# Squaring, casting and subtracting two chunks of pair sums at once, with the pair sums three slots ahead

## The chip, the cores and the metric

The kernel runs on one core of a Trainium2 chip. The metric is the device time of one execution in microseconds (us); the kernel before has a median of 965.59 us over three runs (965.12 to 968.3). The engines named here are PE (TensorE, matmuls), DVE (VectorE), ACT (ScalarE), POOL (GpSimd, which issues the gathers) and SP (which issues the other transfers). Each engine runs its own list of instructions strictly in order, and they meet only at semaphores.

## The reference, cut to what matters

```python
e = stack([tbl_f[ids[:, f]] for f in range(39)], axis=1)     # 2048 x 39 x 16
X0 = Xi = e
for W in (W0, W1):                                           # 39*39 x 128, then 39*128 x 128
    z = einsum('bmd,bnd->bdmn', X0, Xi)                      # all products of two fields
    z = z.reshape(B, 16, 39 * Xi.shape[1])
    Xi = einsum('bdp,po->bod', z, W)
    res.append(Xi)
z = sum(concatenate(res, axis=1), axis=-1)                   # 2048 x 256
h = concatenate([z, dense_ctx], axis=1)                      # 2048 x 272
h = maximum(h @ W_top1 + b_top1, 0)
h = maximum(h @ W_top2 + b_top2, 0)
y = h @ W_top3
```

## The kernel before

The batch of 2048 is cut into 16 tiles of 128 rows (`TILES`). A tile has four quarters (`QUARTERS`), each with 4 of the 16 embedding columns, that is 512 columns of batch and embedding together (`COLS`). A quarter has eight slots (`SLOTS`, the loop over `k`), and in every slot each engine has a fixed list of work, written in the `step` function of its block. That written order is the order of execution: nothing reorders it. Tiles 4 to 13 run in a loop of two tiles for each pass (`Fori`), the others are written out.

Layer 1 needs the products of all pairs of fields. The kernel forms them from squares of pair sums. PE transposes the embeddings of a quarter (`turn_x`), DVE copies them to `x3t` (`copy_x3t`), and `sum_pairs` multiplies `x3t` with a matrix of zeros and ones, so that each of 780 rows holds the sum of one pair of fields. The 780 rows are six chunks of 128 and a rest of 12 (`CHUNKS`, `REST`, seven fills). Each chunk goes this way: `sum_pairs` (PE) writes it into a PSUM bank of `zps`; `square` (ACT) squares it into `zf`; `high` (DVE) rounds `zf` to the matmul's format in `zh`; `low` (DVE) subtracts, so that `zl` holds what the rounding lost; `layer1` (PE) multiplies `zh` and `zl` with the weights, three matmuls for a chunk, and sums in `x1ps`. The layer 1 of a quarter runs one quarter later: in slot k of quarter i PE does chunk k-1 of quarter i-1.

Rings set who waits for whom. `zps` has four banks. `zf` holds four chunks. `zh` and `zl` hold eight chunks, so a chunk's place in `zh` is free only when the layer 1 of the chunk eight before it is done: for chunks 2 to 5 that is a chunk of the quarter before, which layer 1 is just working on. `high` therefore waits for the semaphore `x1_summed`, which `layer1` raises once per chunk.

Beside this, in the same slots, run the layer 2 of the tile before (`turn_x1`, `sum_g`, `layer2` on PE; casts to `x1` and copies to `gt` on ACT and DVE; `spread` on ACT), the dense layers of the tile before that (`top1` to `top3`), and the lookup of seven small tables for the tile after (`pick` on PE, which needs the one-hot matrix that `heat` makes on DVE).

Of the kernel before, what the change touches and what calls it, by code (L numbers as in the profile page):

```python
# [81 lines left out]
def dlrm_tower(nc, ids, ids_rows, dense_t, tables, pick_tables, select, select_t, w0_first, w0_second, w1, w_top1, b_top1, w_top2, b_top2, w_top3, y):  # L82
    with ExitStack() as ctx:
        def sb(name, shape, dt=F32):
            return ctx.enter_context(nc.sbuf_tensor(name, shape, dt))

        def bank(name):
            return ctx.enter_context(nc.psum_tensor(name, [P, 512], F32))
# [11 lines left out]
        x3t = [sb(f"x3t{k}", [PARTS * FIELDS, COLS], BF16) for k in range(2)]  # L100
        zf = [sb(f"zf{k}", [P, COLS]) for k in range(ZRING)]
        zh = sb("zh", [P, SRING, COLS], F32R)
# [57 lines left out]

        zps = [bank(f"zps{k}") for k in range(ZBANKS)]
        x1ps = bank("x1ps")
# [183 lines left out]
        def _(pe):  # L346
# [27 lines left out]
            def turn_x(t, q):  # L374

                pe.wait_ge(xlow_made, t + 1)
                for d in range(DQ):
                    src = xparts[:, q * DQ + d, :, :].rearrange("b k m -> b (k m)")
                    last = pe.transpose(zps[0][0:PARTS * FIELDS, d * (P // 2):(d + 1) * (P // 2)].bitcast(BF16),
                                        src, identb[:])  # L380
                last.then_inc(x_turned, 1)

            def sum_pairs(i, q, c):

                if c == 0:
                    pe.wait_ge(x3t_copied, i + 1)
                elif c < ZBANKS:
                    wait(pe, squared, FILLS * (i - 1) + c + 4)
                else:
                    pe.wait_ge(squared, FILLS * i + c - 2)  # L390
                rows = P if c < CHUNKS else 3 * RROWS
                pe.matmul(zps[ZBANK[c]][0:rows, :], sel[:, c * P:c * P + rows], x3t[q % 2][:],  # L392
                          start=True, stop=True).then_inc(s_summed, 1)

            def layer1(i, q, c):

                pe.wait_ge(low_made, FILLS * i + c + 1)
# [85 lines left out]
            def step(j, u):  # L483
                t = 2 * j + u
                for q in range(QUARTERS):
                    i = QUARTERS * t + q
                    for k in range(SLOTS):
                        if k < FILLS and live(j, u, 0):
                            sum_pairs(i, q, k)
                        if q == 0 and k in (1, 2) and live(j, u, -1):  # L490
                            pick(t + 1, k - 1)
                        if k == 3 and live(j, u, 0 if q < QUARTERS - 1 else -1):
                            wait(pe, squared, FILLS * i + 1)
# [23 lines left out]
            pick(0, 1)  # L517
            turn_x(0, 0)
            run(pe, step)

        @block.scalar
        def _(act):
# [30 lines left out]

            def square(i, q, c):
                act.wait_ge(s_summed, FILLS * i + c + 1)
                wait(act, low_made, FILLS * i + c + 1 - ZRING)
                rows = P if c < CHUNKS else 3 * RROWS
                act.activation(zf[(FILLS * q + c) % ZRING][0:rows, :], zps[ZBANK[c]][0:rows, :],  # L558
                               ACT.Square).then_inc(squared, 1)

            def step(j, u):
                t = 2 * j + u
                for q in range(QUARTERS):
                    i = QUARTERS * t + q
                    for k in range(SLOTS):
# [7 lines left out]
                        if q == 1 and k == 0 and live(j, u, 2):  # L573
                            act.wait_ge(r2_summed, t - 1)
                            act.copy(r2[:], mps[:, 0:P]).then_inc(r2_copied, 1)
                        if k < FILLS and live(j, u, 0):
                            square(i, q, k)
                        if q == 3 and live(j, u, 0):
# [37 lines left out]
            act.wait_ge(dense_w_split, 1)  # L616
            lay_out(0, 0)
            run(act, step)

        @block.vector  # L620
        def _(dve):
# [108 lines left out]
            def copy_x3t(i, q):  # L730
                dve.wait_ge(x_turned, i + 1)
                wait(dve, s_summed, FILLS * (i - 1))
                dve.tensor_copy(x3t[q % 2][:], zps[0][0:PARTS * FIELDS, 0:COLS // 2].bitcast(BF16)  # L733
                                ).then_inc(x3t_copied, 1)

            def high(i, q, c):
                dve.wait_ge(squared, FILLS * i + c + 1)
                src = zf[(FILLS * q + c) % ZRING]
                if c >= 2 and c < CHUNKS:
                    wait(dve, x1_summed, FILLS * (i - 1) + c - 1)  # L740
                elif c < 2:
                    wait(dve, x1_summed, FILLS * (i - 2) + c + 5)
                if c < CHUNKS:
                    dve.tensor_copy(zh[:, (CHUNKS * q + c) % SRING, :], src[:]).then_inc(high_made, 1)  # L744
                else:
                    wait(dve, x1_summed, FILLS * (i - 1))
                    dve.tensor_copy(zrest[q % 2][:], src[0:3 * RROWS, :]).then_inc(high_made, 1)

            def low(i, q, c):

                dve.wait_ge(high_made, FILLS * i + c + 1)
                src = zf[(FILLS * q + c) % ZRING]
                if c < CHUNKS:
                    k = (CHUNKS * q + c) % SRING
                    dve.tensor_tensor(zl[:, k, :], src[:], zh[:, k, :], ALU.subtract).then_inc(low_made, 1)  # L755
                else:
                    rows = slice(RROWS, 2 * RROWS)
                    dve.tensor_tensor(zrest[q % 2][rows, :], src[rows, :], zrest[q % 2][rows, :], ALU.subtract
                                      ).then_inc(low_made, 1)

# [7 lines left out]
            def step(j, u):  # L768
                t = 2 * j + u
                for q in range(QUARTERS):  # L770
                    i = QUARTERS * t + q
                    for k in range(SLOTS):
                        if (q, k) == (0, 0) and live(j, u, -1):
                            heat(t + 1)
                        if k < FILLS and live(j, u, 0):
# [49 lines left out]
            for part in range(PARTS):  # L825
                split_x(0, part)
            copy_x3t(0, 0)
            run(dve, step)


# [63 lines left out]
```

## Time and profile before

| | |
|---|---|
| median of three runs | 965.59 us |
| the profiled execution | 967.81 us, of which its span 966.1 us |
| PE busy | 824.7 us, 85% of the span |
| DVE busy | 731.0 us, 76% |
| ACT busy | 603.7 us, 62% |
| POOL busy | 567.0 us, 59% |
| chain that ended last | PE 51%, DVE 19%, issue 13%, ACT 7%, POOL 7% |

The span is the stretch between the first and the last instruction that the profile recorded. A busy share says how much of it an engine worked; it does not say whom the others wait for. The chain of the work that ended last follows each step back to what released it, and "issue" is time in it in which nothing that the profile shows was waited for. Matmuls overlap in the records, so the pace of PE is read from the distance between starts, not from the durations.

### The profile page before, as it was taken

How to read it: one execution, taken by the hardware profiler on the slowest of the kernel's cores; microseconds unless marked ns; L12 is line 12 of the kernel's file. 1: busy time of each engine (PE TensorE's matmuls, PEld its weight loads, DVE VectorE, ACT ScalarE, POOL GpSimd, SP SyncE). 2: the span in 40 equal slices, each digit the busy share in tenths (PEclk: the TensorE clock that was granted, in tenths of full speed). 3: DMA queues.
4: the chain of work that ended last, by engine and by line, in shares of the span. 5: the costliest groups of instructions: out<-in, count | busy, mean ns of one | idle time of the engine just before them, and what ended most of it. 6: DMA issues, size and time to landing. Idle time of an engine off the chain costs nothing.

```text
span 966.1 us, 16856 instructions
## 1 busy us (share of the span) xinstructions
PE 824.7 (85%) x5182; PEld 686.8 (71%) x5182; DVE 731.0 (76%) x1437; ACT 603.7 (62%) x1073; POOL 567.0 (59%) x554
## 2 busy tenths in 40 slices
PE   1153789999989997999979997998989999999997
PEld 1032567777878786777868776787877778788887
DVE  5174788889787877889767887878768897879741
ACT  0043758686767766685755867576666767677751
POOL 6777777777787877757474776737575571000000
PEclk9996799999999999999989999999989999999999
DMA  8110102011111102001010201101010110000000
GB/s 241 28 43 18 31 6 44 7 25 26 20 30 21 31 8 44 6 18 29 17 31 3 43 6 25 23 16 30 17 31 4 28 19 15 16 14 15 3 1 1
DMA packets 62647, 24.95 MB, mean 26 GB/s; under 512 B 45398, under 2 KB 58860, under 8 KB 62588
## 3 DMA queue, kind: packets, MB, share of 16 engines
q1 hardware_dynamic: 46204, 20.07, 8.1%
q0 software_dynamic: 16384, 4.23, 5.0%
q8 instruction: 21, 0.34, 0.1%
q14 instruction: 38, 0.31, 0.1%
HBM read 19.11 MB, written 5.15 MB: 25 GB/s over the span
## 4 chain that ended last, share of the span: by engine, by line
PE 51%; DVE 19%; issue 13%; ACT 7%; POOL 7%; DVEq 1%; DMA 1%; ACTq 0%; POOLq 0%
PE mps L451 7%; POOL emb L317 7%; PE x1ps L402 6%; PE zps L392 6%; PE x1ps L403 5%; PE x1ps L404 5%; PE gps L440 4%; DVE zl L755 4%; PE gps L441 4%; PE gps L442 4%; DVE x L788 3%; PE mps L472 3%; DVE zh L744 3%; DVE emb L712 3%; PE gps L370 3%
## 5 line engine op out<-in xcount | busy, mean ns | idle before, releaser
L341 POOL DMA_INDIRECT emb<-tbl_dram,ids_tile x448 | 490.0, 1094 | 135.4 <-issue 135.4
L558 ACT ACTIVATE zf<-zps 128x512 f32<-128x512 f32 (+1 forms) x448 | 265.7, 598 | 149.7 <-PE zps L392 141.2
L755 DVE TENSOR_TENSOR zl<-zf,zh 128x512 fp32r<-128x512 f32 x384 | 261.5, 681 | 0.0
L744 DVE CAST zh<-zf 128x512 fp32r<-128x512 f32 x384 | 172.1, 453 | 102.6 <-ACT zf L558 96.2
L402 PE MATMUL x1ps<-zh,w0h 128*128 128x512 f32 x384 | 213.6, 556 | 29.3 <-ACT x1t L571 24.5
L451 PEld LDWEIGHTS mps<-gt,w_sb 128*128 128x128 f32 x1248 | 183.5, 193 | 21.1 <-ACT gt L551 0.9
L451 PE MATMUL mps<-gt,w_sb 128*128 128x128 f32 x1248 | 184.8, 276 | 0.6 <-ACT gt L551 0.6
L392 PE MATMUL zps<-x3t,sel 117*128 117x512 bf16 (+1 forms) x448 | 172.5, 393 | 4.9 <-DVE x3t L733 4.9
L403 PE MATMUL x1ps<-zl,w0h 128*128 128x512 f32 x384 | 154.5, 402 | 0.0
L404 PE MATMUL x1ps<-zh,w0l 128*128 128x512 f32 x384 | 153.5, 400 | 0.0
L402 PEld LDWEIGHTS x1ps<-zh,w0h 128*128 128x128 f32 x384 | 76.2, 198 | 46.3 <-issue 39.6
L544 ACT ACTIVATE xdiag_high<-xd,mask 128x640 fp32r<-128x640 f32 x128 | 105.6, 825 | 0.0
L551 ACT COPY gt<-gps 128x320 f32<-128x320 f32 x128 | 55.9, 436 | 68.9 <-PE gps L442 68.8
L440 PE MATMUL gps<-xdiag_high,x 128*128 128x320 f32 x256 | 85.8, 335 | 6.0 <-DVE x L788 5.5
L404 PEld LDWEIGHTS x1ps<-zh,w0l 128*128 128x128 f32 x384 | 73.8, 192 | 16.6
L403 PEld LDWEIGHTS x1ps<-zl,w0h 128*128 128x128 f32 x384 | 75.1, 196 | 7.0
L441 PE MATMUL gps<-xdiag_low,x 128*128 128x320 f32 x256 | 79.1, 309 | 0.0
L442 PE MATMUL gps<-xdiag_high,x 128*128 128x320 f32 x256 | 78.8, 308 | 0.0
L317 POOL DMA_INDIRECT emb<-tbl_dram,ids_tile x64 | 67.0, 1046 | 19.5 <-issue 18.9
L765 DVE COPY gt<-gps 128x320 f32<-128x320 f32 x128 | 62.3, 487 | 20.7 <-PE gps L442 19.4
L571 ACT COPY x1t<-x1ps 128x512 f32<-128x512 f32 x64 | 67.1, 1049 | 5.7 <-PE x1ps L406 4.1
L586 ACT CAST x<-gps 128x512 fp32r<-128x512 f32 x64 | 37.5, 587 | 52.0 <-PE gps L419 52.0
(97 smaller groups left out, 1133.2 us busy)
## 6 DMA issues: line engine op xcount, KB each, us to landing
emb<-tbl_dram,ids_tile POOLq DMA_INDIRECT x512
xrows<-xr SPq DMA_DIRECT2D x16, 312.0 KB, 2.2
xd<-xrows SPq DMA_DIRECT2D x16, 312.0 KB
id_low<-low_rows SPq DMA_DIRECT2D x16, 224.0 KB, 3.6
wt<-w_top_dram SPq DMA_DIRECT2D x2, 512.0 KB
densef<-dense_t_dram SPq DMA_DIRECT2D x48, 8.0 KB
gt<-pick_tables_dram SPq DMA_DIRECT2D x1, 496.0 KB, 4.3
x1t<-w_first_dram SPq DMA_DIRECT2D x1, 384.0 KB, 5.2
```

The lines of the kernel that those rows point to most:

```text
L317: pool.indirect_dma_start(emb[u][:, f, :], None, tables[f], bass.IndirectOffsetOnAxis(ap=ids_tile[u][:, f:f + 1], axis=0)).then_inc(emb_in ...
L341: pool.indirect_dma_start(emb[u][:, f, :], None, tables[f], bass.IndirectOffsetOnAxis(ap=ids_tile[u][:, f:f + 1], axis=0)).then_inc(emb_in ...
L392: pe.matmul(zps[ZBANK[c]][0:rows, :], sel[:, c * P:c * P + rows], x3t[q % 2][:], start=True, stop=True).then_inc(s_summed, 1)
L402: pe.matmul(x1ps[:], w0h[:, c, :], zh[:, k, :], start=(c == 0), stop=False)
L403: pe.matmul(x1ps[:], w0h[:, c, :], zl[:, k, :], start=False, stop=False)
L404: pe.matmul(x1ps[:], w0l[:, c, :], zh[:, k, :], start=False, stop=False).then_inc(x1_summed, 1)
L440: pe.matmul(out, x1[:, 0, g, :], high, start=True, stop=False)
L441: pe.matmul(out, x1[:, 0, g, :], low, start=False, stop=False)
L451: last = pe.matmul(mps[:, 0:P], w1_sb[:, m, :], gt[:, m, :], start=(m == 0), stop=(m == FIELDS - 1))
L558: act.activation(zf[(FILLS * q + c) % ZRING][0:rows, :], zps[ZBANK[c]][0:rows, :], ACT.Square).then_inc(squared, 1)
L744: dve.tensor_copy(zh[:, (CHUNKS * q + c) % SRING, :], src[:]).then_inc(high_made, 1)
L755: dve.tensor_tensor(zl[:, k, :], src[:], zh[:, k, :], ALU.subtract).then_inc(low_made, 1)
```

## The change

`square`, `high` and `low` now work on two neighbouring chunks (a duo) at once, 1024 columns in one instruction: `zps` becomes one tensor of four banks, `zf` one tensor of four chunks, and the bank order `ZBANK` is changed so that the chunks of a duo lie in neighbouring banks. A quarter now has three duos and the rest, four squares where there were seven (`SQUARES`). The semaphores `squared`, `high_made` and `low_made` count in duos, and the waits on them are rewritten. In `sum_pairs` PE is `LEAD` = 3 slots further ahead: slots 0 to 3 hold fills 3 to 6, slot 4 none, and slots 5 to 7 hold fills 0 to 2 of the next quarter. ACT squares the first duo of the next quarter in slot 6, DVE rounds it in slot 7. The transposed embeddings are written to bank 3 (`XBANK`). `copy_x3t` stays in slot 4 of DVE.

```diff
-ZBANK = [0, 1, 2, 3, 1, 2, 3]
+ZBANK = [0, 1, 2, 3, 0, 1, 2]
+XBANK = 3
+LEAD = 3
+DUOS = CHUNKS // 2
+SQUARES = DUOS + 1
...
             def sum_pairs(i, q, c):
                 if c == 0:
                     pe.wait_ge(x3t_copied, i + 1)
-                elif c < ZBANKS:
-                    wait(pe, squared, FILLS * (i - 1) + c + 4)
-                else:
-                    pe.wait_ge(squared, FILLS * i + c - 2)
+                    wait(pe, squared, SQUARES * (i - 1) + 3)
+                elif c == 2:
+                    wait(pe, squared, SQUARES * i)
+                elif c == 4:
+                    pe.wait_ge(squared, SQUARES * i + 1)
+                elif c == CHUNKS:
+                    pe.wait_ge(squared, SQUARES * i + 2)
...
-                        if k < FILLS and live(j, u, 0):
-                            sum_pairs(i, q, k)
+                        if k < FILLS - LEAD and live(j, u, 0):
+                            sum_pairs(i, q, k + LEAD)
+                        if k >= SLOTS - LEAD and live(j, u, 0 if q < QUARTERS - 1 else -1):
+                            sum_pairs(i + 1, (q + 1) % QUARTERS, k + LEAD - SLOTS)
...
-            def high(i, q, c):
-                dve.wait_ge(squared, FILLS * i + c + 1)
-                src = zf[(FILLS * q + c) % ZRING]
-                if c >= 2 and c < CHUNKS:
-                    wait(dve, x1_summed, FILLS * (i - 1) + c - 1)
-                elif c < 2:
-                    wait(dve, x1_summed, FILLS * (i - 2) + c + 5)
+            def high(i, q, n):
+                dve.wait_ge(squared, SQUARES * i + n + 1)
+                c = 2 * n
+                if n < DUOS:
+                    wait(dve, x1_summed, FILLS * (i - 1) + 2 * n if n > 0 else FILLS * (i - 2) + CHUNKS)
+                    k = (CHUNKS * q + c) % SRING
+                    dve.tensor_copy(zh[:, k:k + 2, :], zf[:, c % ZRING:c % ZRING + 2, :]).then_inc(high_made, 1)
...
-                        if k < FILLS and live(j, u, 0):
-                            high(i, q, k)
-                        if k > 0 and live(j, u, 0):
-                            low(i, q, k - 1)
+                        if k in (1, 3, 5) and live(j, u, 0):
+                            high(i, q, k // 2 + 1)
+                        if k in (0, 2, 4) and live(j, u, 0):
+                            low(i, q, k // 2)
+                        if k == 5 and live(j, u, 0):
+                            low(i, q, DUOS)
+                        if k == 7 and live(j, u, 0 if q < QUARTERS - 1 else -1):
+                            high(i + 1, (q + 1) % QUARTERS, 0)
                         if k == 4 and live(j, u, 0 if q < QUARTERS - 1 else -1):
                             copy_x3t(i + 1, q + 1)
```

How the order moves on PE, in the last quarter of a tile, from slot 5 to the start of the next tile. Before (L392 is `sum_pairs`, L402 to L404 and L406 `layer1`, L451 `layer2`):

```order
L402 MATMUL x1ps<-zh,w0h 128x512 [waits low_made]
L403 MATMUL x1ps<-zl,w0h 128x512
L404 MATMUL x1ps<-zh,w0l 128x512
L451 MATMUL mps<-gt,w_sb 128x128 x2
L392 MATMUL zps<-x3t,sel 96x512 [waits squared]
L402 MATMUL x1ps<-zh,w0h 128x512 [waits low_made]
L403 MATMUL x1ps<-zl,w0h 128x512
L404 MATMUL x1ps<-zh,w0l 128x512
L451 MATMUL mps<-gt,w_sb 128x128 x2
L406 MATMUL x1ps<-zrest,w0restr 128x512 [waits low_made]
L451 MATMUL mps<-gt,w_sb 128x128 x2
L392 MATMUL zps<-x3t,sel 128x512 [waits x3t_copied]
```

The same place now, from slot 4 to slot 5 (L399 is `sum_pairs`, L409 to L411 `layer1`, L458 `layer2`):

```order
L409 MATMUL x1ps<-zh,w0h 128x512 [waits low_made]
L410 MATMUL x1ps<-zl,w0h 128x512
L411 MATMUL x1ps<-zh,w0l 128x512
L458 MATMUL mps<-gt,w_sb 128x128 x2
L399 MATMUL zps<-x3t,sel 128x512 [waits squared,x3t_copied]
L409 MATMUL x1ps<-zh,w0h 128x512 [waits low_made]
```

The first pair sum of the next quarter, with its wait for `x3t_copied`, stood behind the whole quarter's layer 1; it now stands directly behind the layer 1 of chunk 3 and one pair of `layer2` matmuls.

On DVE, in the last quarter of a tile around `copy_x3t` (slots 3 to 6). Before (L744 and L747 are `high`, L755 and L758 `low`, L733 `copy_x3t`):

```order
L744 CAST zh<-zf 128x512 [waits x1_summed,squared]
L755 TENSOR_TENSOR zl<-zf,zh 128x512 [waits high_made]
L733 COPY x3t<-zps 117x512 [waits s_summed,x_turned]
L744 CAST zh<-zf 128x512 [waits x1_summed,squared]
L755 TENSOR_TENSOR zl<-zf,zh 128x512 [waits high_made]
L747 CAST zrest<-zf 96x512 [waits x1_summed,squared]
L755 TENSOR_TENSOR zl<-zf,zh 128x512 [waits high_made]
L758 TENSOR_TENSOR zrest<-zf,zrest 32x512 [waits high_made]
```

Now (L763 and L766 are `high`, L774 and L778 `low`, L753 `copy_x3t`):

```order
L763 CAST zh<-zf 128x1024 [waits x1_summed,squared]
L774 TENSOR_TENSOR zl<-zf,zh 128x1024 [waits high_made]
L753 COPY x3t<-zps 117x512 [waits s_summed,x_turned]
L766 CAST zrest<-zf 96x512 [waits x1_summed,squared]
L778 TENSOR_TENSOR zrest<-zf,zrest 32x512 [waits high_made]
L763 CAST zh<-zf 128x1024 [waits x1_summed,squared]
```

Ahead of `copy_x3t` now stands the rounding of chunks 4 and 5 in one instruction, whose wait is for the layer 1 of chunks 2 and 3 of the quarter before, and the subtraction of both. The last row is the first duo of the next tile.

On DVE in the third quarter of a tile, slots 1 and 2, where `copy_g` copies a group of layer 2 out of PSUM. Before (L765 is `copy_g`):

```order
L744 CAST zh<-zf 128x512 [waits x1_summed,squared]
L755 TENSOR_TENSOR zl<-zf,zh 128x512 [waits high_made]
L765 COPY gt<-gps 128x40x8 [waits g_summed]
L744 CAST zh<-zf 128x512 [waits x1_summed,squared]
L755 TENSOR_TENSOR zl<-zf,zh 128x512 [waits high_made]
L765 COPY gt<-gps 128x40x8 [waits g_summed]
```

Now (L785 is `copy_g`):

```order
L774 TENSOR_TENSOR zl<-zf,zh 128x1024 [waits high_made]
L785 COPY gt<-gps 128x40x8 [waits g_summed]
L763 CAST zh<-zf 128x1024 [waits x1_summed,squared]
L785 COPY gt<-gps 128x40x8 [waits g_summed]
L774 TENSOR_TENSOR zl<-zf,zh 128x1024 [waits high_made]
```

The second of these copies, in slot 1, stands behind the rounding of chunks 2 and 3, which waits for the layer 1 of chunks 0 and 1 of the quarter before; before the change the rounding in that slot waited for none of that quarter.

## Rows read from the trace of the kernel before

**Rows 1.** The page: span, and busy time of each engine with its instructions.

```profile
span 966.1 us, 16856 instructions
PE 824.7 (85%) x5182; PEld 686.8 (71%) x5182; DVE 731.0 (76%) x1437; ACT 603.7 (62%) x1073; POOL 567.0 (59%) x554
```

**Rows 2.** What PE waited for in one tile: us in total, times, longest.

```profile
PE gps L370 <- DVE xrem L691: 1.6, 1, 1.6
PE x1ps L402 <- ACT x1t L571: 0.8, 1, 0.8
PE gps L419 <- DVE xdh L701: 0.5, 1, 0.5
PE gps L419 <- DVE x L788: 0.4, 1, 0.4
PE gps L440 <- DVE x L788: 0.4, 1, 0.4
```

**Rows 3.** PE in the last quarter: start, duration, line, tiles, count.

```profile
263.37 0.39 PE L404 MATMUL x1ps<-zh,w0l 128*128 128x512 f32 x1
263.60 0.60 PE L451 MATMUL mps<-gt,w_sb 128*128 128x128 f32 x4
264.04 0.38 PE L392 MATMUL zps<-x3t,sel 117*96 117x512 bf16 x1
```

**Rows 4.** A copy on DVE that waited for a matmul, and that matmul.

```profile
243.89 0.31 PE L442 MATMUL gps<-xdiag_high,x 128*128 128x320 f32 x1
244.23 0.49 DVE L765 COPY gt<-gps 128x320 f32<-128x320 f32 x1 [0.46 <-PE gps L442]
```

**Rows 5.** DVE without waits: rounding, subtraction and the copy to x3t.

```profile
222.26 0.43 DVE L744 CAST zh<-zf 128x512 fp32r<-128x512 f32 x1
222.60 0.69 DVE L755 TENSOR_TENSOR zl<-zf,zh 128x512 fp32r<-128x512 f32 x1
223.21 0.42 DVE L733 COPY x3t<-zps 117x512 bf16<-117x512 bf16 x1
```

**Rows 6.** Groups by line: busy us, mean ns of one, idle before them.

```profile
L558 ACT ACTIVATE zf<-zps 128x512 f32<-128x512 f32 (+1 forms) x448 | 265.7, 598 | 149.7 <-PE zps L392 141.2 <-DVE zl L755 4.3 <-DVE zrest L758 0.7
L799 DVE TENSOR_SCALAR xdiag_low<-xdl,mask 128x640 fp32r<-128x640 f32 x64 | 35.3, 555 | 0.1
L651 DVE TENSOR_TENSOR gt<-gt,picks_high 128x992 f32<-128x992 f32 x1 | 1.2, 1191 | 0.0
L649 DVE CAST picks_high<-gt 128x992 bf16<-128x992 f32 x1 | 0.7, 674 | 0.0
```

**Rows 7.** Start of the copy to xr, once for each tile, on the chain.

```profile
306.65 1.31 ACT xr L530
754.09 1.32 ACT xr L530
860.61 1.31 ACT xr L530
```

**Rows 8.** One turn of the loop: DVE, PE and ACT, and the instruction queue.

```profile
377.78 0.45 DVE L691 TENSOR_SCALAR xrem<-id_low,lane 128x896 bf16<-128x896 bf16 x1 [2.39 <-issue]
378.36 0.28 PE L370 MATMUL gps<-picks_high,xrem 128*128 128x128 bf16 x1 [4.08 <-DVE xrem L691]
374.54 0.58 ACT L558 ACTIVATE zf<-zps 128x512 f32<-128x512 f32 x1
q14 instruction: 2, 0.02, 1.1%
```

**Rows 9.** Three stretches: busy us (instructions) of each engine, TensorE clock, DMA.

```profile
108.50:115.30 6.80, 6.12 (x30) 4.41 (x31) 3.58 (x8) 2.63 (x4) 5.17 (x6) 0.50 0.46 90
213.60:267.00 53.40, 50.05 (x326) 41.97 (x323) 45.46 (x90) 37.91 (x69) 41.51 (x42) 1.00 0.14 24
374.70:485.80 111.10, 101.26 (x646) 85.25 (x646) 89.96 (x177) 75.23 (x135) 72.49 (x71) 0.98 0.13 21
```

**Rows 10.** The idle time of PE before the stretch at the lower clock.

```profile
109.19 0.29 PE L370 MATMUL gps<-picks_high,xrem 128*128 128x128 bf16 x1 [3.38 <-DVE xrem L691]
```

More of the change, by code:

```diff
@@ L100, in dlrm_tower @@
         x3t = [sb(f"x3t{k}", [PARTS * FIELDS, COLS], BF16) for k in range(2)]
-        zf = [sb(f"zf{k}", [P, COLS]) for k in range(ZRING)]
+        zf = sb("zf", [P, ZRING, COLS])
         zh = sb("zh", [P, SRING, COLS], F32R)
@@ L158, in dlrm_tower @@
         xrows = nc.dram_tensor("xrows", [TILES, P, D, FIELDS], F32, kind="Internal").ap()
-        zps = [bank(f"zps{k}") for k in range(ZBANKS)]
+        zps = ctx.enter_context(nc.psum_tensor("zps", [P, ZBANKS, COLS], F32))
         x1ps = bank("x1ps")
@@ L378, in turn_x @@
                     src = xparts[:, q * DQ + d, :, :].rearrange("b k m -> b (k m)")
-                    last = pe.transpose(zps[0][0:PARTS * FIELDS, d * (P // 2):(d + 1) * (P // 2)].bitcast(BF16),
+                    last = pe.transpose(zps[0:PARTS * FIELDS, XBANK, d * (P // 2):(d + 1) * (P // 2)].bitcast(BF16),
                                         src, identb[:])
@@ L386, in sum_pairs @@
                     pe.wait_ge(x3t_copied, i + 1)
-                elif c < ZBANKS:
-                    wait(pe, squared, FILLS * (i - 1) + c + 4)
-                else:
-                    pe.wait_ge(squared, FILLS * i + c - 2)
+                    wait(pe, squared, SQUARES * (i - 1) + 3)
[5 more added lines that the diff above has]
+                    pe.wait_ge(squared, SQUARES * i + 2)
                 rows = P if c < CHUNKS else 3 * RROWS
-                pe.matmul(zps[ZBANK[c]][0:rows, :], sel[:, c * P:c * P + rows], x3t[q % 2][:],
+                pe.matmul(zps[0:rows, ZBANK[c], :], sel[:, c * P:c * P + rows], x3t[q % 2][:],
                           start=True, stop=True).then_inc(s_summed, 1)
             def layer1(i, q, c):
-                pe.wait_ge(low_made, FILLS * i + c + 1)
+                pe.wait_ge(low_made, SQUARES * i + c // 2 + 1)
                 if c == 0:
@@ L492, in step @@
                         if k == 3 and live(j, u, 0 if q < QUARTERS - 1 else -1):
-                            wait(pe, squared, FILLS * i + 1)
+                            pe.wait_ge(squared, SQUARES * i + 2)
                             if q < QUARTERS - 1:
@@ L518, in _ @@
             turn_x(0, 0)
+            for c in range(LEAD):
+                sum_pairs(0, 0, c)
             run(pe, step)
@@ L552, in copy_g, with square @@
                          gps[g % 2][:, 0:GB * MX].rearrange("n (b m) -> n m b", b=GB)).then_inc(g_even, 1)
[L554 to L559, printed above, removed]
+            def square(i, q, n):
+                act.wait_ge(s_summed, FILLS * i + min(2 * n + 2, FILLS))
+                wait(act, low_made, SQUARES * i + n - 1)
+                if n < DUOS:
+                    c = 2 * n
+                    act.activation(zf[:, c % ZRING:c % ZRING + 2, :].rearrange("p c n -> p (c n)"),
+                                   zps[:, ZBANK[c]:ZBANK[c] + 2, :].rearrange("p c n -> p (c n)"),
+                                   ACT.Square).then_inc(squared, 1)
+                else:
+                    act.activation(zf[0:3 * RROWS, CHUNKS % ZRING, :], zps[0:3 * RROWS, ZBANK[CHUNKS], :],
+                                   ACT.Square).then_inc(squared, 1)
             def step(j, u):
@@ L575, in step @@
                             act.copy(r2[:], mps[:, 0:P]).then_inc(r2_copied, 1)
-                        if k < FILLS and live(j, u, 0):
-                            square(i, q, k)
+                        if k in (0, 2, 4) and live(j, u, 0):
+                            square(i, q, k // 2 + 1)
+                        if k == 6 and live(j, u, 0 if q < QUARTERS - 1 else -1):
+                            square(i + 1, (q + 1) % QUARTERS, 0)
                         if q == 3 and live(j, u, 0):
@@ L617, in _ @@
             lay_out(0, 0)
+            square(0, 0, 0)
             run(act, step)
@@ L745, in high, with low @@
                 else:
                     wait(dve, x1_summed, FILLS * (i - 1))
[L747 to L753, printed above, removed]
+                    dve.tensor_copy(zrest[q % 2][:], zf[0:3 * RROWS, CHUNKS % ZRING, :]).then_inc(high_made, 1)
+            def low(i, q, n):
+                dve.wait_ge(high_made, SQUARES * i + n + 1)
+                c = 2 * n
+                if n < DUOS:
@@ L827, in _ @@
             copy_x3t(0, 0)
+            high(0, 0, 0)
             run(dve, step)
```

15 lines of the change are left out of this document (8 added, 7 removed).

## The prediction, as it was written before the run

> **What bounds the kernel now.** I read the page's busy times first. PE is busy 824.7 us of 966.1, DVE 731.0, ACT 603.7 and POOL 567.0 [rows 1]. PE is the nearest to full, so the question for the whole argument is how long PE stands idle in each tile, and on whom it waits.
>
> The list of waits, cut to one tile of 53.5 us, answers that: 1.6 us for the one-hot matrix of `heat`, 0.8 for `x1t`, and 0.5, 0.4 and 0.4 in the layer 2 of the second quarter, 3.7 us in all [rows 2]. The rest of a tile is matmuls at PE's own pace. The reader is to see that no wait for a pair sum, a square or a subtraction is among them: the path that this change shortens is hidden already.
>
> The third view is the chain, for the period of two tiles. From one `xr` copy to the same copy two tiles later it is 860.61 - 754.09 = 106.5 us without a turn of the loop; from 306.65 to 754.09 lie four such pairs with one turn each, 447.4 us or 111.9 a pair [rows 7]. So each turn costs 5.35 us and the four cost 21.4. The timeline at a turn shows where: DVE stands idle 2.39 us under "issue" before `heat`, PE therefore 4.08 us instead of 1.6 [rows 2, 8], and the clock of TensorE, 1.00 in a stretch of one tile without a turn, is 0.98 on average over a pair with one [rows 9]. ACT passes its turn in the same pass: its first square stands at 374.54, long before PE goes on [rows 8].
>
> **The wide operations.** The change takes away 3 of 7 squares, and 3 of 6 roundings and subtractions of full chunks, in each of 64 quarters. That looks like many fixed costs saved, but little is. DVE without waits starts a rounding, the subtraction 0.34 us behind it and the next operation 0.61 us behind that: 0.95 a chunk, 1.90 for two [rows 5]. For 1024 columns I take 0.70 and 1.22 us from the rows of 992 columns (674 and 1191 ns) [rows 6]. Each overlaps the next by 0.08 us (222.60 + 0.69 - 223.21) [rows 5]: 1.76 a duo, or 1.87 where a subtraction follows its own rounding at once. So DVE saves 0.03 to 0.14 us a duo, 6 to 27 us in 192 duos, on an engine that PE does not wait for by its load. I count it at nothing. The square of 1024 columns lies between one and two of 598 ns [rows 6]; I take 1.0. ACT has 149.7 us of idle time before its squares, so that is hidden too, except in the chain to `heat` below.
>
> **What the three slots of lead add.** PE's first pair sum of the next quarter now stands at the start of slot 5, with its wait for `x3t_copied`. `copy_x3t` on DVE is still behind the subtraction of slot 4, and this behind the rounding of chunks 4 and 5. That rounding waits until the layer 1 of chunks 2 and 3 of the quarter before is done, since it overwrites their places in `zh`; and chunk 3 is what PE multiplies in slot 4 itself. So the work is now serial: PE's slot 4, rounding, subtraction, copy, PE's slot 5. Everything on PE is queued behind that pair sum, and DVE cannot run ahead.
>
> Its price in the last quarter, counted from the start of PE's next instruction after the layer 1 of chunk 3. That layer 1 ends 0.16 us later (263.37 + 0.39 - 263.60) [rows 3], and DVE starts 0.03 after a matmul's end (243.89 + 0.31, 244.23) [rows 4]: 0.19. Rounding 0.70, 0.03 to the subtraction (same latency), subtraction 1.22, less 0.08 overlap, copy 0.42 [rows 5, 6], 0.03 back to PE. The sum is 2.51. PE has 0.44 us of `layer2` to do meanwhile (263.60 to 264.04) [rows 3], and the modelled end of its last matmul covers 0.16 more. The profile will show 1.9 us of idle time. In the second and third quarter one more DVE operation and one more piece of PE work lie between, which I let cancel: 1.9 each. In the first quarter the `xdiag_low` multiplication of 0.56 us [rows 6] comes between on DVE alone: 2.3. From the second quarter of the batch on there are 62 such copies, 15 of them in first quarters: 47 x 1.9 + 15 x 2.3 = 124 us. The bounds of one wait: 1.7 if a wide rounding costs no more than a narrow one (0.43) [rows 5], 2.3 if wide operations cost as much as two.
>
> A second, smaller wait of this kind: in slot 1 of the third quarter a `gt` copy stands behind the rounding of chunks 2 and 3, which now waits for layer 1 of chunk 1, in PE's slot 2, and PE wants the copied bank in that same slot. That is 0.19 + 0.70 - 0.08 + 0.49 + 0.03 = 1.33 us [rows 4, 6] from which part of a layer 2 group is to be taken; between 0 and 1.3, I take 0.7. Over 15 tiles 10.5 us.
>
> **What goes.** With PE later by 2 us in each quarter, while ACT and DVE have nothing more to do, the waits of 0.8, 0.5, 0.4 and 0.4 us should be gone: 2.1 x 15 = 31.5 us. The wait for `heat` stays in part: ahead of it are now the wide square and the wide rounding of the next duo (0.4 and 0.3 us longer), but the rest's subtraction and one chunk's (0.68 each) are done earlier. Between 0 and 1.6 I take 0.7: 0.9 x 15 = 13.5 us less.
>
> The loop's turn: DVE had 177 and ACT 135 recorded instructions in a pass [rows 9]. The change takes 48 from DVE, 129 are left, fewer than ACT has now, and ACT passes its turn without the stop. In the 5 us at DVE's turn two packets of the instruction queue, 0.02 MB, are moved [rows 8]. I expect the stop to go: 21.4 us less.
>
> The Trainium skill (Runtime: NRT & Kernel Launch, section Instruction fetch mechanics) says that an engine keeps only a small part of its program at hand, and that a taken branch to a part no longer there must fetch it first. The trace agrees, with 2.39 us and two fetched packets on DVE's turn; by that rule a DVE loop shorter than ACT's turns freely, by the row alone it might not.
>
> At full clock that makes 124 + 10.5 - 31.5 - 13.5 - 21.4 = 68 us more.
>
> **The clock.** A wait of 1.6 us leaves TensorE at its upper level (2.4 GHz), clock 1.00 [rows 2, 9]. After 3.38 us it ran at the lower one (1.2 GHz), 0.50 in the stretch behind it [rows 9, 10]. The new waits of 1.9 to 2.3 us lie between; no row shows such a one. If none lowers the clock it costs nothing, if all do, 62 times the price of a fall. That price I take from a loop's turn: 5.35 us less the longer wait (4.1 - 1.6) leaves 2.85. A mean of 2.0 us lies 0.4 of 1.8 us on the way from 1.6 to 3.38, so I let 22% of the waits lower it: 14 x 2.85 = 39 us.
>
> The profiled execution took 967.8 us, 2.2 above the median. 967.8 + 68 + 39 = 1075; against the median 1073.
>
> **Rivals.** First, the waits land as said but the clock holds: 1073 - 39 = 1034. For it: the waits are nearer to 1.6 than to 3.4. Against: four of them in a tile.
>
> Second, the clock falls after half of them or more: 31 x 2.85 = 88 in place of 39, 1122. Each fall lengthens PE's slots, not DVE's chain, so it does not feed itself.
>
> Third, DVE's stop at the turn stays although its loop is shorter: 21 us more, 1094. It would be seen as 2.4 us of "issue" before `heat`.
>
> Fourth, the kernel is not slower. The place is the wait for `x3t_copied` in slot 5: if PE had enough work behind the layer 1 of chunk 3, it would cost nothing, and what goes, 66 us, would be left: about 900. It decides from 0.9 us a wait: (66.4 - 10.5) / 62. For it: all other waits of PE do shrink. Against: PE has 0.44 us there, and the order puts the copy behind a rounding that PE itself releases in slot 4. A late DVE makes it longer, not shorter.
>
> **How the numbers follow.** The forecast 1073 has a chance of 0.52 (its own range 1045 to 1105), clock holds 0.20, falls more often 0.14, the stop stays 0.08, not slower 0.06. Without the last, all is slower by far more than 0.3%, which is about what a measurement of this kernel can tell from no change. So faster 0.05, same 0.01, slower 0.94. The range reaches from below the case without falls, with narrower waits (62 x 0.3 = 19 us less), to the case with many: 1015 to 1120.
>
> **What would show it.** Right, step by step: PE's matmul of `sum_pairs` idle behind DVE's `x3t`, some 60 times, about 2 us each, 120 us in all; the rounding of 1024 columns near 0.70 us and started just behind the layer 1's last matmul; the waits for `x1t` and in layer 2 mostly gone; no "issue" before `heat`; the clock below 1.00 in all thirds of the span. Wrong: a total below 60 us on `x3t` would break the main term; a clock of 1.00 throughout the second one; waits near 3 us would say that DVE has more in that chain than I counted.

## The result, and the profile after

The changed kernel takes 1086.45 us (median of 4 runs, 1077.53 to 1091.25) against 966.5 us before (4 runs): a ratio of 1.123, 95% interval 1.115 to 1.131. It is slower by 120 us; 1073 was predicted, 107 us slower. The profiled execution took 1087.41 us, its span is 1085.6.

The page of the changed kernel: span and busy times, TensorE's clock in 40 slices of the span (in tenths of full speed; 9 is 90% or more), and the instruction queue of DVE's and the other engines' programs. They answer to [rows 1].

```profile
span 1085.6 us, 15605 instructions
PE 871.6 (80%) x5182; PEld 717.9 (66%) x5182; DVE 696.6 (64%) x1053; ACT 574.5 (53%) x881; POOL 581.6 (54%) x554
PEclk9987799999999989989999999999999898998999
q14 instruction: 15, 0.12, 0.0%
```

The span is 119.5 us longer. PE is idle 1085.6 - 871.6 = 214.0 us instead of 966.1 - 824.7 = 141.4, and busy 46.9 us longer with the same 5182 matmuls. So 72.6 us are waiting, and 46.9 us go with a lower clock: from 100 to 850 us it is 0.93 on average, against 0.98 in the kernel before. DVE and ACT have less to do than before; neither is the bound.

What PE waited for in the whole span (total, times, longest), the view of [rows 2]. 11.1 us of the third row belong to the start of the program.

```profile
PE zps L399 <- DVE x3t L753: 116.9, 64, 3.2
PE gps L447 <- DVE gt L785: 23.6, 30, 1.2
PE gps L374 <- DVE xrem L711: 16.1, 11, 11.1
PE x1ps L409 <- ACT x1t L588: 4.7, 16, 0.8
PE gps L426 <- DVE x L812: 0.8, 2, 0.5
```

PE waits for the copy to `x3t` in every quarter; the kernel before has three such waits in its whole span, 4.9 us in all, within the first 100 us. The waits of [rows 2] for `x1t` and in layer 2 have nearly gone; `heat` (the `xrem` row) costs little.

One such wait, in a last quarter. The timeline's rows are start, duration, engine, line, operation, and in brackets the idle time ahead and who ended it; compare [rows 3 to 5].

```profile
474.99 0.39 PE L411 MATMUL x1ps<-zh,w0l 128*128 128x512 f32 x1
475.22 0.61 PE L458 MATMUL mps<-gt,w_sb 128*128 128x128 f32 x4
475.42 0.69 DVE L763 CAST zh<-zf 128x1024 fp32r<-128x1024 f32 x1 [1.04 <-PE x1ps L411]
476.15 1.23 DVE L774 TENSOR_TENSOR zl<-zf,zh 128x1024 fp32r<-128x1024 f32 x1
477.29 0.42 DVE L753 COPY x3t<-zps 117x512 bf16<-117x512 bf16 x1
477.84 0.39 PE L399 MATMUL zps<-x3t,sel 117*128 117x512 bf16 x1 [2.01 <-DVE x3t L753]
```

Read it downwards: the last matmul of layer 1, chunk 3, ends at 475.38. The rounding, which had been waiting for it, starts 0.04 us later, subtraction and copy follow, and PE goes on 2.62 us after its own `layer2` began. PE releases DVE, and DVE then holds PE.

The Trainium skill (Perfetto Trace Analysis, section Tensor Engine Instruction) says that DVE and ACT keep strictly to the order of their instructions. The trace agrees: the copy, whose data were turned a slot earlier, starts at 477.29, behind the subtraction.

The wide operations themselves, in the groups by line (busy us, mean ns of one, idle before them), the view of [rows 6]:

```profile
L571 ACT ACTIVATE zf<-zps 128x1024 f32<-128x1024 f32 x192 | 197.2, 1028 | 185.2 <-PE zps L399 177.9
L763 DVE CAST zh<-zf 128x1024 fp32r<-128x1024 f32 x192 | 136.8, 713 | 239.0 <-PE x1ps L411 229.7
L774 DVE TENSOR_TENSOR zl<-zf,zh 128x1024 fp32r<-128x1024 f32 x192 | 233.7, 1217 | 1.4
```

0.70, 1.22 and 1.0 us were predicted. The 229.7 us in the middle row are the other half of the story: the rounding waits for layer 1.

### The profile page after: what moved, and what is told of

Read it like the earlier page. It is cut to its first block, busy times and chain, and to the rows that moved or that the text cites. A ratio compares the mean times of both kernels' runs of the same rounds, so it can differ in the third digit from the quotient of the medians.

```text
span 1085.6 us, 15605 instructions
## 1 busy us (share of the span) xinstructions
PE 871.6 (80%) x5182; PEld 717.9 (66%) x5182; DVE 696.6 (64%) x1053; ACT 574.5 (53%) x881; POOL 581.6 (54%) x554
## 4 chain that ended last, share of the span: by engine, by line
PE 67%; DVE 11%; issue 10%; POOL 6%; ACT 4%; DVEq 1%; DMA 1%; ACTq 0%; POOLq 0%
PE mps L458 10%; PE x1ps L409 9%; PE zps L399 9%; PE x1ps L411 8%; PE x1ps L410 8%; POOL emb L321 6%; DVE zl L774 4%; PE gps L447 4%; PE gps L448 3%; PE gps L449 3%; DVE zh L763 3%; PE mps L479 3%; DVE x3t L753 2%; PE gps L426 2%; PE gps L374 2%
## 5 line engine op out<-in xcount | busy, mean ns | idle before, releaser
L345 POOL DMA_INDIRECT emb<-tbl_dram,ids_tile x448 | 505.4, 1128 | 135.8 <-issue 135.8
L571 ACT ACTIVATE zf<-zps 128x1024 f32<-128x1024 f32 x192 | 197.2, 1028 | 185.2 <-PE zps L399 177.9
L763 DVE CAST zh<-zf 128x1024 fp32r<-128x1024 f32 x192 | 136.8, 713 | 239.0 <-PE x1ps L411 229.7
L399 PE MATMUL zps<-x3t,sel 117*128 117x512 bf16 (+1 forms) x448 | 183.7, 419 | 125.0 <-DVE x3t L753 116.9
L774 DVE TENSOR_TENSOR zl<-zf,zh 128x1024 fp32r<-128x1024 f32 x192 | 233.7, 1217 | 1.4
L409 PE MATMUL x1ps<-zh,w0h 128*128 128x512 f32 x384 | 218.8, 570 | 5.0 <-ACT x1t L588 4.7
L458 PEld LDWEIGHTS mps<-gt,w_sb 128*128 128x128 f32 x1248 | 195.2, 204 | 25.5 <-ACT gt L562 0.9
L458 PE MATMUL mps<-gt,w_sb 128*128 128x128 f32 x1248 | 194.2, 286 | 0.6 <-ACT gt L562 0.6
L410 PE MATMUL x1ps<-zl,w0h 128*128 128x512 f32 x384 | 164.5, 429 | 0.0
L411 PE MATMUL x1ps<-zh,w0l 128*128 128x512 f32 x384 | 163.2, 425 | 0.0
L399 PEld LDWEIGHTS zps<-x3t,sel 117*128 117x128 bf16 (+1 forms) x448 | 48.0, 108 | 163.0 <-issue 95.4
L785 DVE COPY gt<-gps 128x320 f32<-128x320 f32 x128 | 62.4, 487 | 72.0 <-PE gps L449 70.0
L447 PE MATMUL gps<-xdiag_high,x 128*128 128x320 f32 x256 | 87.6, 342 | 24.2 <-DVE gt L785 23.6
L409 PEld LDWEIGHTS x1ps<-zh,w0h 128*128 128x128 f32 x384 | 80.4, 209 | 19.7 <-issue 16.8
L411 PEld LDWEIGHTS x1ps<-zh,w0l 128*128 128x128 f32 x384 | 79.9, 208 | 18.9
```

What stands on the lines that cost most here:

```text
L345: pool.indirect_dma_start(emb[u][:, f, :], None, tables[f], bass.IndirectOffsetOnAxis(ap=ids_tile[u][:, f:f + 1], axis=0)).then_inc(emb_in ...
L399: pe.matmul(zps[0:rows, ZBANK[c], :], sel[:, c * P:c * P + rows], x3t[q % 2][:], start=True, stop=True).then_inc(s_summed, 1)
L447: pe.matmul(out, x1[:, 0, g, :], high, start=True, stop=False)
L458: last = pe.matmul(mps[:, 0:P], w1_sb[:, m, :], gt[:, m, :], start=(m == 0), stop=(m == FIELDS - 1))
L571: act.activation(zf[:, c % ZRING:c % ZRING + 2, :].rearrange("p c n -> p (c n)"), zps[:, ZBANK[c]:ZBANK[c] + 2, :].rearrange("p c n -> p ( ...
L763: dve.tensor_copy(zh[:, k:k + 2, :], zf[:, c % ZRING:c % ZRING + 2, :]).then_inc(high_made, 1)
```

## The experiments

Nine kernels ran. "Before" took 967.1 to 967.4 us beside them. A ratio under 1 is faster than the kernel before. All versions with wide operations turn their loop without the stop of [rows 8]; this alone is worth 20 us, as the run with DVE's loop moved shows. Against that run, at 947.1 us, the changed kernel is 139 us slower.

| kernel | us | against before | PE's waits for x3t, us |
|---|---|---|---|
| changed kernel | 1086.5 | 1.123 | 116.9 |
| copy one slot earlier | 962.9 | 0.996 (0.994 to 0.997) | 4.7 |
| pair sums one slot later | 993.4 | 1.028 (1.026 to 1.030) | 41.4 |
| filler matmuls | 1053.7 | 1.091 (1.089 to 1.092) | 30.1 |
| wide operations, no lead | 966.7 | 1.000 (0.999 to 1.001) | 44.9 |
| lead, one-chunk operations | 1004.2 | 1.037 (1.035 to 1.039) | 73.6 |
| the same, copy one slot earlier | 985.2 | 1.019 (1.016 to 1.021) | 1.7 |
| before, DVE's loop moved | 947.1 | 0.979 (0.977 to 0.981) | 6.0 |
| copy earlier, roundings last | 946.0 | 0.978 (0.976 to 0.979) | 8.5 |
| the same, heat earlier | 936.7 | 0.968 (0.967 to 0.970) | 10.0 |

**The copy one slot earlier.** On DVE `copy_x3t` moves from slot 4 to the front of slot 3, ahead of the rounding of chunks 4 and 5:

```
+  if k == 3 and live(j, u, 0 if q < QUARTERS - 1 else -1):
+      copy_x3t(i + 1, q + 1)
   if k in (1, 3, 5) and live(j, u, 0):
       high(i, q, k // 2 + 1)
...
-  if k == 4 and live(j, u, 0 if q < QUARTERS - 1 else -1):
-      copy_x3t(i + 1, q + 1)
```

> The changed kernel with copy_x3t one slot earlier on DVE, ahead of the wide rounding of chunks 4 and 5 instead of behind its subtraction. Theory (the wait of PE for x3t is made by the place of the copy behind a rounding that PE itself releases): the 116.9 us of waits for x3t fall under 20 us, no wait of 2 us in the quarters is left, the clock is near 1.00 again, and about 76 us that the low clock cost come back too: 1087 - 117 - 76 = 894 us, between 880 and 930. Rival 1 (the wide operations are too slow a chain for three slots of lead, wherever the copy stands): the idle time turns up behind the squares, the roundings or the subtractions instead, and the time stays above 1000 us. Rival 2 (the copy goes, but the clock had nothing to do with the waits): about 970 us.

962.9 us, 124 less. Waits of PE in this kernel (two more rows of it behind), and DVE's wait for layer 1:

```profile
PE zps L399 <- DVE x3t L753: 4.7, 6, 2.0
PE gps L447 <- DVE gt L785: 23.4, 30, 0.8
PE x1ps L409 <- ACT x1t L588: 10.9, 18, 1.3
PE gps L426 <- DVE x L812: 8.4, 15, 0.6
DVE zh L763 <- PE x1ps L411: 122.7, 78, 3.5
```

The same slot of the last quarter in its timeline:

```profile
428.61 0.42 DVE L753 COPY x3t<-zps 117x512 bf16<-117x512 bf16 x1
429.73 0.69 DVE L763 CAST zh<-zf 128x1024 fp32r<-128x1024 f32 x1 [0.71 <-PE x1ps L411]
429.98 0.38 PE L399 MATMUL zps<-x3t,sel 117*128 117x512 bf16 x1
```

The rounding still waits for layer 1, 122.7 us in all; but the copy is done before it, and PE's pair sum follows without a gap. That shows the cause: not the rounding's wait, but what stood behind it. The amount fell short of the expected 894 us. PE's busy time is 822.0 us, 49.6 less, so the clock did come back, and 112 us of waits for `x3t` went; but idle time fell only by 214.0 - 139.4 = 74.6 us. Some 38 us came back elsewhere: 9 for squares, nearly all in the first 100 us of the program, and about 29 in the rows for `x1t`, `x`, `xdh` and `heat`. The late PE had hidden these waits, and an early one shows them again. Most of the rest of the shortfall is the clock, which gave 49.6 us where 76 were expected.

**Pair sums one slot later.** PE's sums of chunks 0 and 1 of the next quarter both in slot 6, so that the layer 1 of chunk 4 lies ahead of the wait:

```
-  if k >= SLOTS - LEAD and live(j, u, 0 if q < QUARTERS - 1 else -1):
-      sum_pairs(i + 1, (q + 1) % QUARTERS, k + LEAD - SLOTS)
+  if k == 6 and live(j, u, 0 if q < QUARTERS - 1 else -1):
+      for c in range(2):
+          sum_pairs(i + 1, (q + 1) % QUARTERS, c)
+  if k == 7 and live(j, u, 0 if q < QUARTERS - 1 else -1):
+      sum_pairs(i + 1, (q + 1) % QUARTERS, 2)
```

> The changed kernel, with PE's pair sums of the next quarter's chunks 0 and 1 both in slot 6 in place of slots 5 and 6; DVE's order is untouched, so the copy is still behind the rounding that PE releases. PE now has the layer 1 of chunk 4 (three matmuls, about 1.2 us) in front of its wait. Theory (the price of a wait is the chain of 2.5 us less what PE has to do behind the layer 1 of chunk 3): the waits for x3t fall from 1.83 to about 0.6 us each, 37 us in all, too short to lower the clock, and the time is about 1087 - 80 - 76 = 930 us, between 900 and 970. Rival (DVE's chain shifts with PE, since it is late by its own load): the waits stay near 1.8 us and the time above 1050 us.

993.4 us, 93 less, where about 156 were expected.

```profile
PE zps L399 <- DVE x3t L756: 41.4, 34, 2.5
PE gps L447 <- DVE x L815: 11.3, 15, 1.3
```

About 1.2 us of work took 1.1 to 1.2 us off the waits in last and first quarters (from 150 us on 0.87 is left where 2.01 was, and 1.20 to 1.36 where 2.35 to 2.50 were); in second and third quarters none is left there. So a wait is the chain less what PE has to do meanwhile, and the rival (DVE late by itself) is out. The total is short for the reasons above. Of the 75.5 us of waits that went, 23 came back, 11.3 of them for `x` and 8 for `heat`; and PE's busy time fell by 42 us (871.6 to 829.3), where 76 were expected of the clock, although the clock is at 0.99 from 100 to 850 us.

**Filler matmuls.** Seven matmuls whose result is overwritten, ahead of PE's wait; the chain on DVE is untouched:

```
   if c == 0:
-      pe.wait_ge(x3t_copied, i + 1)
       wait(pe, squared, SQUARES * (i - 1) + 3)
+      if not isinstance(i, int) or i > 0:
+          for _ in range(FILLERS):    # 7
+              pe.matmul(zps[:, ZBANK[0], :], sel[:, 0:P], x3t[1 - q % 2][:], start=True, stop=True)
+      pe.wait_ge(x3t_copied, i + 1)
```

> The changed kernel, with seven matmuls that compute nothing of use ahead of PE's wait for x3t, about 1.5 us of work at the upper clock where PE was idle for 1.83 us. The chain on DVE stays as it is. It measures the clock's share alone. Theory (each wait also lowers the clock about every second time, and that costs some 76 us in all beside the waits): the granted clock is near 1.00, the idle time on x3t falls to about 0.3 us each, and the time is 1087 - 76 = 1011 us, between 1000 and 1040. Rival (the low clock falls into time that PE would wait anyway): the clock is near 1.00 but the time stays within 1070 to 1090 us.

1053.7 us. One window, the stretch from 100 to 850 us (busy us of PE, PEld, DVE, ACT and POOL with their instructions, then TensorE's clock and DMA), first of the changed kernel:

```profile
100.00:850.00 750.00, 635.85 (x3777) 525.57 (x3776) 512.40 (x768) 427.17 (x653) 475.51 (x442) 0.93 0.11 19
```

and of the kernel with fillers:

```profile
100.00:850.00 750.00, 692.38 (x4297) 545.36 (x4296) 534.89 (x801) 445.66 (x678) 512.62 (x462) 1.00 0.11 20
```

The fillers in the groups by line:

```profile
L394 PE MATMUL zps<-x3t,sel 117*128 117x512 bf16 x441 | 106.4, 381 | 1.2 <-ACT zf L575 1.2
```

and what is left of the wait:

```profile
PE zps L403 <- DVE x3t L757: 30.1, 48, 1.6
```

The clock is at 1.00 in place of 0.93, so the idle time is what lowered it. PE's busy time without the fillers is 910.5 - 106.4 = 804 us, 67 less than in the changed kernel. The time fell by only 33 us because the fillers were no clean fit: they take 106.4 us and fill 116.9 - 30.1 = 87. 67 less those 19 and some 13 us of other idle time that grew gives the 35 us between the two spans. So the clock's price is about 50 us by the earlier copy and up to 67 by this run. The expected 1011 us had put the clock at 76 and left out the 19 and the 13.

**Wide operations without the lead.** `LEAD = 0`, the squares in slots 1, 3, 5 and 6, the roundings in 2, 4, 6 and 7, the subtractions in 3, 5 and 7, the transposes in slot 5 and the copy at the front of DVE's slot 6:

```
-LEAD = 3
+LEAD = 0
...
+  if k == 6 and live(j, u, 0 if q < QUARTERS - 1 else -1):
+      copy_x3t(i + 1, q + 1)
+  if k in (2, 4, 6, 7) and live(j, u, 0):
+      high(i, q, (k - 1) // 2)
```

> The wide operations alone: pair sums in slots 0 to 6 as before (no lead), squares, roundings and subtractions of 1024 columns as in the changed kernel, copy_x3t ahead of the rounding of chunks 4 and 5. Theory (the wide operations cost nothing on PE's path and end the stop at the loop's turn; all the loss is the lead's): no wait of PE of 1 us or more for x3t, no idle time under issue ahead of heat, 967 - 21 = 946 us, between 930 and 965. Rival (operations twice as long make each handover later, so that wide operations lose by themselves): PE waits for x3t or squares in each quarter, 62 times 1 us or more, and the time is above 1000 us.

966.7 us, the time of before to 0.1%: neither the gain nor the loss.

```profile
PE gps L374 <- DVE xrem L708: 49.5, 15, 13.4
PE zps L399 <- DVE x3t L750: 44.9, 18, 19.7
```

Without the start of the program `heat` costs (49.5 - 13.4) / 14 = 2.6 us in every tile, where [rows 2] show 1.6 away from a turn, and the copy (44.9 - 19.7) / 17 = 1.5 us. The stop at the turn is gone (15 instruction packets, as in the changed kernel), but the longer handovers take the gain again. So the wide operations alone are neutral only because they end the stop; against the 947.1 us of the run with DVE's loop moved they lose 20. The loss of 120 us needs the lead.

**The lead alone.** On the kernel before: `LEAD`, `ZBANK` and `XBANK` as in the change, squares three slots ahead, operations of one chunk; the copy stays in slot 4:

```
+  if k < FILLS - LEAD and live(j, u, 0):
+      square(i, q, k + LEAD)
+  if k >= SLOTS - LEAD and live(j, u, 0 if q < QUARTERS - 1 else -1):
+      square(i + 1, (q + 1) % QUARTERS, k + LEAD - SLOTS)
```

> The lead alone, on the kernel before: pair sums and squares of one chunk each, three slots further ahead, chunk 0 and its subtraction on DVE one slot ahead of where they were, the roundings of chunks 2 to 6 and copy_x3t in their old slots. The copy now stands behind the rounding of chunk 4, which waits for the layer 1 of chunk 2, one PE slot earlier than chunk 3. Theory (it takes the lead and the two-chunk rounding together: only the rounding of chunks 4 and 5 as one waits for chunk 3): the waits for x3t stay under 40 us, the stop at the loop's turn stays, and the time is 950 to 985 us. Rival (the lead by itself makes PE wait for the copy): waits for x3t above 80 us and a time above 1030 us.

1004.2 us: between the two, and my theory missed.

```profile
PE zps L394 <- DVE x3t L743: 73.6, 51, 3.4
ACT zf L564 <- DVE zl L765: 119.2, 111, 2.0
DVE zh L754 <- PE x1ps L406: 18.3, 22, 2.0
```

The lead by itself makes PE wait for the copy, at 73.6 us. The rounding hardly waits for layer 1 here (18.3 us instead of 229.7), so it is another chain. In one last quarter DVE works without a wait from 429.55 us to the copy at 438.24, for which PE then waits 1.87 us: DVE comes to the copy late through the work in front of it, while ACT waits for subtractions to free `zf`. Together with the wide operations the same lead costs 120 us, alone, with the stop at the turn still there, 37. What both have in common is the copy's place behind work of its own slot. The next run tests that.

**The lead alone, copy one slot earlier.** The same move as in the first experiment:

```
-  if k == 4 and live(j, u, 0 if q < QUARTERS - 1 else -1):
+  if k == 3 and live(j, u, 0 if q < QUARTERS - 1 else -1):
       copy_x3t(i + 1, q + 1)
```

> The lead alone with operations of one chunk, and copy_x3t one slot earlier on DVE, ahead of the rounding of chunk 3 instead of behind the subtraction in slot 4. In the lead alone the waits for x3t came to 73.6 us although DVE waited only 18.3 us for layer 1 there. Theory (what makes PE wait is the copy's place in DVE's order behind work that comes after PE's slots; the two-chunk rounding only lengthens it): the waits for x3t fall under 15 us and the time is 1004 - 59 - 8 for the clock = 937 us, between 925 and 960, with the stop at the loop's turn still there. Rival (with one-chunk operations DVE's order is full and DVE itself is late, whatever comes first): the idle time moves to layer 1 or the squares, the time stays above 980 us.

985.2 us: the waits for `x3t` went, as said, but only 19 of the expected 67 us came.

```profile
PE zps L394 <- DVE x3t L743: 1.7, 3, 0.7
PE gps L372 <- DVE xrem L701: 46.6, 15, 14.1
PE gps L442 <- DVE x L804: 14.3, 20, 0.9
ACT zf L564 <- DVE zl L765: 208.2, 173, 3.1
```

The wait moved: `heat` rose from 22.8 to 46.6 us, `x` by 21 us, and ACT now waits 208.2 us for subtractions. With one-chunk operations the lead couples ACT to DVE through the four places of `zf`. So the copy's place explains the waits for `x3t`, but not the 18 us that this kernel still loses. Which of DVE's instructions sets that pace was not tried.

**Before, with DVE's loop moved.** 84 waits that are satisfied already (42 instructions) ahead of the loop; in the loop nothing changes:

```
+  for _ in range(84):
+      dve.wait_ge(ident_made, 2)
   heat(0)
```

> The kernel before, with 84 waits on DVE that are long satisfied (42 instructions) ahead of its loop, so that the loop of 370 instructions begins further on in its program; nothing in the loop changes. Theory (the stop of 2.4 to 3 us at the turn comes from fetching, and the loop as it lay touched one block of instructions more than DVE keeps; moved on to the start of a block it fits): no idle time under issue ahead of heat, every pair of tiles takes 107 us, and the time is 967 - 20 = 947 us. Rival (the stop comes from the length of the loop or the branch itself, wherever it lies): 967 us as before.

947.1 us, as expected. The timeline at the turn of [rows 8]:

```profile
373.40 0.45 DVE L691 TENSOR_SCALAR xrem<-id_low,lane 128x896 bf16<-128x896 bf16 x1
373.98 0.23 PE L370 MATMUL gps<-picks_high,xrem 128*128 128x128 bf16 x1 [1.60 <-DVE xrem L691]
```

and the instruction queue:

```profile
q14 instruction: 19, 0.16, 0.1%
```

No "issue" ahead of `heat`, and PE waits the 1.60 us of any tile where [rows 8] show 4.08. The queue fetched 19 packets; the page of before has 38. The trace has 370 instructions of DVE from one turn to the next in both kernels. They turn without a stop when they lie elsewhere, so it was the place and not the length alone. Where the loop now lies against the blocks that the expectation speaks of, no row shows. The Trainium skill (Runtime: NRT & Kernel Launch, section Instruction fetch mechanics) says that a taken branch to a part of the program no longer at hand has to fetch it first, in blocks; the trace agrees, with 19 packets saved by a shift of the start.

**Roundings last.** The kernel with the early copy; in each slot the rounding now stands behind the slot's other work on DVE:

```
-  if k in (1, 3, 5) and live(j, u, 0):
-      high(i, q, k // 2 + 1)
...
   if (q, k) in SPLIT_X and live(j, u, -1):
       split_x(t + 1, SPLIT_X.index((q, k)))
+  if k in (1, 3, 5) and live(j, u, 0):
+      high(i, q, k // 2 + 1)
```

> The kernel with the early copy of x3t (962.9 us), and on DVE, in each slot with a wide rounding, the rounding put behind the slot's other work (the gt copies, the subtractions for x1, the xdiag_low multiplications). Theory (the waits for gt, 23.4 us, and for x, 12.5 us, are the same mistake in small: short work that PE wants at once stands behind a rounding that waits for PE): they fall under 6 us in all and the time is 963 - 30 = 933 us, between 920 and 945. Rival (the roundings come later now, and PE waits for zl or the squares instead): the idle time moves to layer 1 or to the pair sums and the time stays above 955 us.

946.0 us: 17 of the expected 30 us. Of the 23.4 us for `gt` under 0.6 is left; the waits for `x` rose from 12.5 to 20.3.

```profile
PE gps L426 <- DVE x L806: 15.0, 28, 0.7
PE gps L447 <- DVE x L806: 5.3, 14, 1.4
PE zps L399 <- DVE x3t L753: 8.5, 18, 1.8
```

**Heat earlier, the last pair sum behind layer 1.** Two more edits:

```
-  if (q, k) == (0, 0) and live(j, u, -1):
-      heat(t + 1)
+  if (q, k) == (3, 7) and live(j, u, -2):
+      heat(t + 2)
...
+  if k == SLOTS - 1 and live(j, u, 0 if q < QUARTERS - 1 else -1):
+      sum_pairs(i + 1, (q + 1) % QUARTERS, k + LEAD - SLOTS)
```

> As the run before, and two more edits: heat for the next tile stands at the end of the fourth quarter, one slot ahead of where it was and ahead of the wide rounding there; and in slot 7 PE's pair sum stands behind the rest's layer 1, so that 0.2 us more of work cover the copy of x1t. Theory (both waits, 12.8 us after the start for the one-hot matrix and 10.9 us for x1t, go or shrink to a third): 933 - 16 = 917 us, between 905 and 930. Rival (with PE near its own pace other waits of 0.3 us and more come up, above all for squares): no more than 5 us better than the run before.

936.7 us, 9 us better than the run before and 3.2% faster than the kernel before.

```profile
PE gps L374 <- DVE xrem L713: 12.5, 2, 11.2
PE x1ps L409 <- ACT x1t L590: 5.7, 19, 1.3
DVE zh L765 <- PE x1ps L411: 36.5, 48, 1.7
```

The wait for `heat` is gone but for the start; that for `x1t` fell from 7.2 to 5.7 us, not by two thirds. The loss of the change is gone once nothing that PE wants soon stands behind a rounding. But of the 30 us below the kernel before, 20 are the stop at the turn, which the moved loop alone ends: against its 947.1 us only 10 are left. That kernel still waits 35.8 - 12.3 = 23.5 us for `heat` outside the start, and moving `heat` was not tried there. So these runs do not show that the lead and the wide operations pay by themselves.

## Why the prediction was right, and where it was not

**The main term held.** 124 us were predicted for PE's waits for `x3t`, 116.9 were measured. The chain was to take 2.51 us and 1.9 of idle time; it took 2.62 and 2.01. The four waits of one tile, from the first copy of a tile on:

```profile
477.84 0.39 PE L399 MATMUL zps<-x3t,sel 117*128 117x512 bf16 x1 [2.01 <-DVE x3t L753]
493.85 0.39 PE L399 MATMUL zps<-x3t,sel 117*128 117x512 bf16 x1 [2.50 <-DVE x3t L753]
507.58 0.39 PE L399 MATMUL zps<-x3t,sel 117*128 117x512 bf16 x1 [1.98 <-DVE x3t L753]
528.53 0.39 PE L399 MATMUL zps<-x3t,sel 117*128 117x512 bf16 x1 [0.83 <-DVE x3t L753]
```

The last quarter 2.01 (1.9), the first 2.50 (2.3), the second 1.98 (1.9). The third was wrong: 0.83 in place of 1.9. "Which I let cancel" was the step that failed there: a wait for `gt` of 0.75 us in the same quarter takes part of the chain's time already.

**The `gt` copy was sized at less than half:** 23.6 us against 10.5. The price of 0.7 was right (0.8); but it occurs twice in a third quarter, behind the rounding of chunks 2 and 3 and behind that of chunks 4 and 5, and I counted one place.

**What went.** Of 2.1 us a tile for `x1t` and in layer 2 about 0.3 is left for `x1t` (4.7 us, 16 times). `heat` costs (16.1 - 11.1) / 15 = 0.3 us a tile, where I left 0.7. The experiments add what the prediction lacked: these waits were not removed but covered, and the earlier copy brought about 29 us of them back. That is also why the fourth rival ("not slower") would not have given 900 us: with the wait for `x3t` gone the kernel takes 962.9. The estimate added gains that exist only while PE is late.

**The stop at the turn** went, as said: 15 packets in the instruction queue instead of 38. The reason given, a shorter loop than ACT's, is not shown: the loop of before stops or not by where it starts, at the same length, and whether the new loop, 276 instructions long, turns freely by its length or by its place was not tried. That the 21.4 us came as forecast may be luck.

**The clock was undersized.** Put into idle and busy time, I predicted 124 + 10.5 - 31.5 - 13.5 - 4 x 2.5 = 79.5 us more idle, of which 72.6 came, and 39 - 4 x 2.85 = 27.6 us more busy, of which 46.9 came. So the 13 us by which 1073 was too low are the clock's (19 too little) less 7 of waiting. That the waiting comes so close is luck in part: the waits for `x3t` were 7 us too high, those for `gt` 13 too low, and what went was, by difference, 116.9 + 23.6 - 72.6 = 68 us, where 55 were counted. The step that failed is the interpolation by a wait's length: 22% of the waits lowering the clock at 2.85 us each. Stretches behind the four waits above (length, PE busy and its matmuls, clock, DMA share and GB/s):

```profile
478.10:481.70 3.60, 3.60 (x12) 0.53 0.07 7
494.10:497.70 3.60, 3.60 (x25) 1.00 0.06 7
507.80:511.40 3.60, 3.60 (x17) 0.67 0.03 5
528.80:532.40 3.60, 3.60 (x14) 0.59 0.27 93
```

The longest wait, 2.50 us, left the clock at its upper level (2.4 GHz). The shortest, 0.83, was followed by the lower one (1.2 GHz); ahead of it, with 0.7 us of work between, stands a wait of 0.75 for `gt`. The same windows over the whole span show 0.67 or less behind 33 of the 64 copies: in last quarters, with waits of 2.0 us, behind 13 of 15 after the first 100 us; in second quarters, mostly with the same 2.0, behind 7 of 16; in first quarters, mostly with 2.35 to 2.50, behind 4 of 16. So a longer wait did not lower it more often. It fell about every second time, the condition of the second rival, and a fall cost about 47 to 67 us over 33, 1.4 to 2.0 us. The forecast of 39 us had too few falls at too high a price each, two errors that partly cancel. What decides between two waits was not settled by these runs.

## What to carry to other kernels

Where two engines hand work to and fro, look in each engine's order for short work that the other wants soon, and for what stands in front of it: an instruction that waits for that other engine makes both serial, however fast it is. Running further ahead can help only when every producer of the early work moves ahead too; here one copy left one slot behind cost 124 us. And do not add up the waits that a late engine hides: they return when it is on time. Compare with a version of the old kernel that has been given the same side effects: here 20 us of the best version's gain came from where a loop lies.

## What was not expected of the hardware

A loop of 370 instructions on DVE stopped at its turns by where its start lay: 42 instructions put ahead of it took 20 us off a kernel of 967 us. And the length of PE's idle time did not tell whether the clock fell: behind one wait of 2.50 us it stayed at 1.00, and behind one of 0.83, with another of 0.75 close ahead, it was at 0.59.
